# Moving the copy, the turn and the scaling of y around the start of the next block (graph heat diffusion with layer norm, 8 cores)

## Chip, cores, metric

One Trainium2 chip, all eight cores, each working alone on its own 512 of the 4096 rows of the result; nothing is exchanged between them. The metric is device time in microseconds of the slowest core, median over runs. Before: 259.15 us (three runs, 258.14 to 259.23).

## What is computed

```python
coefs = jnp.exp(-evals * t_eff)[:, None]          # 4096 numbers
x_spec = jnp.einsum('nk,nc->kc', adj, x)          # adj.T @ x
out = jnp.einsum('nk,kc->nc', adj, coefs * x_spec)
x = _layernorm(x + out, axis=-1)
```

adj is 4096 x 4096 and x is 4096 x 128, both fp32. The kernel computes the first product, x_spec, whole on every core (so every core reads all 64 MB of adj), and of the second product only the core's own 512 rows.

## The kernel before

**Tiles.** The columns of adj are cut into nine blocks: 256, seven times 512, 256. For a block, TensorE sums x^T @ adj[:, block] over all 4096 rows into one bank of PSUM, `y_ps`, which has two banks so that the next block can begin at once. adj arrives as 64 loads of 1 MB (`raw`, ten slots, SyncE's queue), and each load is worked off in chunks, mostly 128 x 1024, which is two tiles of 128 rows. There are 142 chunks; the blocks begin at chunks 0, 16, 36, 52, 68, 84, 100, 116 and 132, so that a full block has 16 chunks of 1024 (the second has 20, as its first ones are narrower).

**fp32 as two halves.** Each chunk is split: ScalarE writes the rounded part `a_hi` (`split_high`, L293), VectorE the remainder `a_lo = raw - a_hi` (`split_low`, L366), each into one of 7 buffers. TensorE does six matmuls on a chunk: four with `a_hi` (L444 with x_hi, L445 with x_lo) and then two with `a_lo` (L448).

**After a block.** Its y (128 x width) is finished once its last chunk is done. Four steps follow: ScalarE copies it to SBUF (`copy_y`, L307); TensorE turns it, four transposes (`turn_y`, L479); VectorE scales it by the coefficients (`scale_y`, L383) into `s_sb`; ScalarE and VectorE split that into s_hi (`spectrum_high`, L314) and s_lo (`spectrum_low`, L390). Then TensorE adds the block's part of the second product (`second_product`, L486, L487, L490), three matmuls for each 128 columns. This needs the core's own rows turned, which is the work of `turn` (L469), from one load of each block (`own_load`), and of `evict_high` and `evict_low` (L300, L371).

**Order.** Each engine runs its instructions in the order in which they are written. That order is made by hand: `plan()` (L94 to L119) gives for every chunk c which of these steps stand beside it. TensorE does the chunk and then its steps (L496 to L508). ScalarE and VectorE run ahead by AHEAD = 4: in round c they first split chunk c + 4 and then do the steps of c (L316 to L336 and L393 to L407). With `after` the first chunk of the next block, a middle block (the second to the seventh, b = 1 to 6) has had `copy_y` at after + 2, `turn_y` at after + 3, `scale` at after + 6, `high` and `low` at after + 7, and the second products at after + 11 to after + 14. The turns of the own rows are at after + 10 to after + 13.

**Waits.** `split_high(h)` waits for its load and for chunk h - 7 to be done by TensorE, as that frees its buffer (L289 to L292). `copy_y(b)` waits until the last chunk of b is done (L303), `turn_y(b)` until y is copied (L474), `scale_y(b)` until y is turned (L376), `spectrum_high(b)` until it is scaled (L310), `spectrum_low(b)` until s_hi is there (L389). SyncE issues load l once `a_lo` of load l - 10 has been made (L258), and after a load with own rows also once these are turned (L261).

```python
316            for c in range(-AHEAD, CHUNKS):
317                h = c + AHEAD
321                    split_high(h)
331                for kt in beside["evict"].get(c, []):
332                    evict_high(kt)
333                for b in beside["copy_y"].get(c, []):
334                    copy_y(b)
335                for b in beside["high"].get(c, []):
336                    spectrum_high(b)
```

Of the kernel before, what the change touches and what calls it, by code (L numbers as in the profile page):

```python
# [36 lines left out]
LAST = BLOCKS - 1  # L37
# [45 lines left out]
def own_load(b):  # L83
    return FIRST_LOAD[b] + OWN_AT[b]
# [9 lines left out]
def plan():  # L94

    beside = {name: {} for name in ("turn", "evict", "copy_y", "turn_y", "scale", "high", "low", "second")}

    def add(name, c, what):
        beside[name].setdefault(c, []).append(what)

    for b in range(BLOCKS):
        after, tiles = FIRST_CHUNK[b + 1], WIDTHS[b] // P
        own = CHUNKS_THROUGH[own_load(b)]
        for j in range(tiles):
            add("turn", own + j, FIRST_KT[b] + j)
            add("evict", own + j + 3, FIRST_KT[b] + j)
        if b == LAST:
            continue

        copy, scale, second = (-1, 1, 7) if b == 0 else (2, 5, 8) if b == LAST - 1 else (2, 6, 11)  # L110
        add("copy_y", after + copy, b)
        add("turn_y", after + 3, b)
        add("scale", after + scale, b)
        add("high", after + scale + 1, b)
        add("low", after + scale + 1, b)
        for j in range(tiles):
            if b < LAST - 1 or j < 2:
                add("second", after + second + j, FIRST_KT[b] + j)
    return beside  # L119


def heat_layernorm(nc, x, adj, evals, t, out):
    beside = plan()

    with ExitStack() as ctx:
# [427 lines left out]
```

## Time and profile before

| | |
|---|---|
| median of 3 runs | 259.15 us (258.14 to 259.23) |
| profiled execution: its own time | 258.29 us |
| its span, slowest core (core 2) | 256.7 us |
| spans of cores 0 to 7 | 250.4, 255.7, 256.7, 256.4, 254.2, 253.7, 254.1, 252.8 us |
| TensorE matmul busy | 233.7 us (91%) |
| VectorE busy | 192.3 us (75%) |
| ScalarE busy | 168.5 us (66%) |
| DMA moved | 69.75 MB, mean 272 GB/s |

The span runs from the first to the last instruction of a core; 1.6 us of the execution's time lies around it. A busy TensorE is one with a matmul under way; since matmuls overlap, the distance from one start to the next tells its pace, not the duration shown.

### The profile page before, as it was taken

What the parts mean: (1) busy time and instruction counts of PE and PEld (TensorE: products, weight loads), DVE (VectorE), ACT (ScalarE), POOL (GpSimd) and SP (SyncE); (2) the same over time, 40 slices, a digit from 0 to 9 for tenths busy, and PEclk for the clock granted to TensorE, in tenths of its full rate; (3) what the DMA queues carried; (4) which work ended last, traced back from release to release, by engine and by line L of the source; (5) the groups of instructions that cost most, each with busy time, mean ns of one, the idle gap of its engine ahead of it and who ended that gap; (6) DMA issues with size and microseconds to landing.
All of it is one profiled execution on the core that took longest, in us unless ns stands there. A gap on an engine that the chain in (4) does not pass through costs nothing.

```text
span 256.7 us, 4013 instructions; the slowest of 8 cores (250.4 to 256.7 us)
## 1 busy us (share of the span) xinstructions
PE 233.7 (91%) x1152; PEld 190.9 (74%) x1152; DVE 192.3 (75%) x215; ACT 168.5 (66%) x210; POOL 1.9 (1%) x8
## 2 busy tenths in 40 slices
PE   4599967799959999999999999999999999999971
PEld 2487744568748888888888888888888888889950
DVE  1377856477998898988799779986898699965313
ACT  2379666466876787777777667866787578755112
POOL 2000000000000000000000000000000000000000
PEclk9799999999979999999999999999999999999998
DMA  6999999999999999999999999998999899600001
GB/s 86 281 272 239 293 267 342 325 341 347 338 347 340 345 340 343 345 338 324 346 311 350 306 315 296 342 347 267 313 317 351 286 281 315 223 0 4 0 0 45
DMA packets 14053, 69.75 MB, mean 272 GB/s; under 512 B 1600, under 2 KB 1872, under 8 KB 6992
## 3 DMA queue, kind: packets, MB, share of 16 engines
q1 hardware_dynamic: 13824, 69.34, 83.2%
q8 instruction: 11, 0.18, 0.4%
q0 software_dynamic: 64, 0.02, 0.2%
q10 hardware_dynamic: 144, 0.13, 0.2%
q14 instruction: 10, 0.08, 0.1%
HBM read 69.22 MB, written 0.26 MB: 271 GB/s over the span
## 4 chain that ended last, share of the span: by engine, by line
PE 70%; DMA 16%; SPq 8%; issue 2%; ACT 1%; DVE 1%; ACTq 0%; DVEq 0%
PE y_ps L444 19%; PE y_ps L448 19%; PE y_ps L445 18%; DMA raw<-adj 16%; SPq L245 5%; PE turn_ps L469 4%; SPq L250 3%; PE o_ps L486 3%; PE o_ps L490 3%; PE o_ps L487 3%; PE yt_ps L479 2%; ACT a_hi L293 1%; DVE a_lo L366 0%; ACT y_sb L347 0%; DVE stats L412 0%
## 5 line engine op out<-in xcount | busy, mean ns | idle before, releaser
L366 DVE TENSOR_TENSOR a_lo<-raw,a_hi 128x1024 fp32r<-128x1024 f32 (+1 forms) x142 | 156.2, 1118 | 45.0 <-ACT a_hi L293 41.9
L293 ACT ACTIVATE a_hi<-raw 128x1024 fp32r<-128x1024 f32 (+1 forms) x142 | 136.1, 973 | 65.0 <-PE y_ps L448 38.1
L444 PE MATMUL y_ps<-a_hi,x_hi 128*128 128x512 f32 (+1 forms) x288 | 108.3, 382 | 9.9 <-ACT a_hi L293 9.5
L445 PE MATMUL y_ps<-a_hi,x_lo 128*128 128x512 f32 (+1 forms) x288 | 105.0, 370 | 0.0
L448 PE MATMUL y_ps<-a_lo,x_hi 128*128 128x512 f32 (+1 forms) x288 | 84.1, 375 | 0.8 <-DVE a_lo L366 0.5
L444 PEld LDWEIGHTS y_ps<-a_hi,x_hi 128*128 128x128 f32 x288 | 55.2, 192 | 22.6 <-issue 14.0
L448 PEld LDWEIGHTS y_ps<-a_lo,x_hi 128*128 128x128 f32 x288 | 51.8, 191 | 13.9 <-issue 4.7
L445 PEld LDWEIGHTS y_ps<-a_hi,x_lo 128*128 128x128 f32 x288 | 55.4, 192 | 8.5
L371 DVE TENSOR_TENSOR at_lo<-turn_ps,at_hi 128x512 fp32r<-128x512 f32 x32 | 21.9, 684 | 0.0
L300 ACT ACTIVATE at_hi<-turn_ps 128x512 fp32r<-128x512 f32 x32 | 18.6, 580 | 1.3 <-PE turn_ps L469 1.3
L469 PE MATMUL turn_ps<-ident,raw 128*128 128x128 f32 x128 | 19.2, 272 | 0.0
L469 PEld LDWEIGHTS turn_ps<-ident,raw 128*128 128x128 f32 x128 | 15.9, 140 | 3.8
L486 PE MATMUL o_ps<-at_hi,s_hi 128*128 128x512 f32 x32 | 14.1, 442 | 1.5 <-ACT s_hi L314 1.5
L487 PE MATMUL o_ps<-at_lo,s_hi 128*128 128x512 f32 x32 | 12.5, 392 | 0.0
L490 PE MATMUL o_ps<-at_hi,s_lo 128*128 128x512 f32 x32 | 12.3, 394 | 0.0
L383 DVE TENSOR_TENSOR s_sb<-yt_ps,coef 128x512 f32<-128x512 f32 (+1 forms) x9 | 5.6, 626 | 7.3 <-PE yt_ps L479 7.3
L314 ACT ACTIVATE s_hi<-s_sb 128x512 fp32r<-128x512 f32 (+1 forms) x9 | 5.3, 584 | 6.2 <-DVE s_sb L383 6.2
L360 DVE TENSOR_TENSOR x_lo<-raw,x_hi 128x512 fp32r<-128x512 f32 x8 | 5.5, 688 | 4.1 <-ACT x_hi L285 4.1
L307 ACT ACTIVATE y_sb<-y_ps 128x512 f32<-128x512 f32 (+1 forms) x9 | 4.8, 532 | 4.9 <-PE y_ps L448 4.9
L479 PE MATMUL yt_ps<-ident,y_sb 128*128 128x128 f32 x32 | 5.2, 284 | 2.9 <-ACT y_sb L307 2.9
L486 PEld LDWEIGHTS o_ps<-at_hi,s_hi 128*128 128x128 f32 x32 | 6.1, 189 | 2.2 <-issue 1.7
L479 PEld LDWEIGHTS yt_ps<-ident,y_sb 128*128 128x128 f32 x32 | 4.0, 142 | 4.2 <-issue 3.3
(38 smaller groups left out, 51.1 us busy)
## 6 DMA issues: line engine op xcount, KB each, us to landing
raw<-adj SPq DMA_DIRECT2D x55, 1024.0 KB, 21.4
raw<-adj SPq DMA_DIRECT2D x28, 256.0 KB, 8.5
raw<-x SPq DMA_DIRECT2D x8, 256.0 KB, 7.7
raw<-adj SPq DMA_DIRECT2D x4, 512.0 KB, 13.0
out<-y_sb SPq DMA_DIRECT2D x1, 128.0 KB, 1.9
out<-y_sb ACTq DMA_DIRECT2D x1, 128.0 KB, 2.0
evals_sb<-evals POOLq DMA_DIRECT2D x1, 16.0 KB, 6.1
t_sb<-t POOLq DMA_DIRECT2D x1, 0.5 KB, 7.8
```

What stands on the lines that cost most here:

```text
L293: act.activation(split_chunk(a_hi, c), raw_chunk(c), ACT.Copy).then_inc(a_hi_ready, 1)
L300: act.activation(at_hi[:, kt % TURNED], turn_ps[:, kt % OT], ACT.Copy).then_inc(at_hi_ready, 1)
L366: dve.tensor_tensor(split_chunk(a_lo, c), raw_chunk(c), split_chunk(a_hi, c).bitcast(F32), ALU.subtract).then_inc(a_lo_ready, 1)
L371: dve.tensor_tensor(at_lo[:, kt % TURNED], turn_ps[:, kt % OT], at_hi[:, kt % TURNED].bitcast(F32), ALU.subtract).then_inc(at_lo_ready, 1)
L444: pe.matmul(y, x_hi[:, n], hi[:, columns], start=c == FIRST_CHUNK[b] and i == 0, stop=False)
L445: pe.matmul(y, x_lo[:, n], hi[:, columns], start=False, stop=False)
L448: last = pe.matmul(y, x_hi[:, n], lo[:, columns], start=False, stop=c == FIRST_CHUNK[b + 1] - 1 and i == len(tiles) - 1)
L469: last = pe.transpose(turn_ps[:, kt % OT, u * P:(u + 1) * P], raw[:, own_load(b) % RAW, start:start + P], ident[:])
L479: last = pe.transpose(yt_ps[:, j * C:(j + 1) * C], y_sb[:, j * P:(j + 1) * P], ident[:])
L486: pe.matmul(o_ps[:], spectrum(s_hi, kt), at_hi[:, kt % TURNED], start=False, stop=False)
L487: pe.matmul(o_ps[:], spectrum(s_hi, kt), at_lo[:, kt % TURNED], start=False, stop=False)
L490: pe.matmul(o_ps[:], spectrum(s_lo, kt), at_hi[:, kt % TURNED], start=False, stop=kt == KT - 1).then_inc(second_done, 1)
```

## The change

In `plan()`, for the blocks b = 1 to 6, the copy of y stands beside chunk after + 0 and not after + 2, the turn beside after + 5 and not after + 3, the scaling beside after + 4 and not after + 6; the splits of s follow the scaling by one chunk, as before, and so move from after + 7 to after + 5. The first block and the eighth keep their numbers, the last has none. No instruction is added or removed.

```diff
-        copy, scale, second = (-1, 1, 7) if b == 0 else (2, 5, 8) if b == LAST - 1 else (2, 6, 11)
+        copy, turn, scale, second = (-1, 3, 1, 7) if b == 0 else (2, 3, 5, 8) if b == LAST - 1 else (0, 5, 4, 11)
         add("copy_y", after + copy, b)
-        add("turn_y", after + 3, b)
+        add("turn_y", after + turn, b)
         add("scale", after + scale, b)
         add("high", after + scale + 1, b)
         add("low", after + scale + 1, b)
```

## Rows read from the trace of the kernel before

**Rows 1.** The page, busy time of the engines, and the span in 40 slices:

```profile
PE 233.7 (91%) x1152; PEld 190.9 (74%) x1152; DVE 192.3 (75%) x215; ACT 168.5 (66%) x210; POOL 1.9 (1%) x8
...
PEclk9799999999979999999999999999999999999998
DMA  6999999999999999999999999998999899600001
```

**Rows 2.** Core 2 by stretches: length, busy time of each engine, granted clock, DMA:

```profile
40.00:62.00 22.00, 18.99 (x86) 13.68 (x84) 14.30 (x13) 12.20 (x12) 0.00 (x0) 1.00 1.00 342
...
70.30:74.00 3.70, 0.76 (x6) 0.59 (x5) 3.70 (x4) 3.04 (x4) 0.00 (x0) 0.96 0.99 343
74.00:76.70 2.70, 2.70 (x8) 2.13 (x7) 2.08 (x3) 1.91 (x3) 0.00 (x0) 0.50 0.99 346
```

```profile
98.00:125.00 27.00, 27.00 (x131) 22.34 (x130) 22.88 (x23) 19.70 (x24) 0.00 (x0) 1.00 0.98 341
```

**Rows 3.** Waits of TensorE, total us, times, longest: cores 2, 3, 0:

```profile
PE yt_ps L479 <- ACT y_sb L307: 2.9, 1, 2.9
```

```profile
PE yt_ps L479 <- ACT y_sb L307: 3.0, 1, 3.0
```

```profile
PE yt_ps L479 <- ACT y_sb L307: 1.2, 1, 1.2
```

**Rows 4.** ScalarE in order of time, core 2, around chunk 36 + 4:

```profile
68.51 1.06 ACT L293 ACTIVATE a_hi<-raw 128x1024 fp32r<-128x1024 f32 x1
69.48 0.57 ACT L300 ACTIVATE at_hi<-turn_ps 128x512 fp32r<-128x512 f32 x1
69.95 1.05 ACT L293 ACTIVATE a_hi<-raw 128x1024 fp32r<-128x1024 f32 x1
71.65 1.06 ACT L293 ACTIVATE a_hi<-raw 128x1024 fp32r<-128x1024 f32 x1 [0.66 <-DMA raw<-adj]
72.62 0.58 ACT L307 ACTIVATE y_sb<-y_ps 128x512 f32<-128x512 f32 x1
73.09 1.05 ACT L293 ACTIVATE a_hi<-raw 128x1024 fp32r<-128x1024 f32 x1
74.94 2.00 ACT L293 ACTIVATE a_hi<-raw 128x1024 fp32r<-128x1024 f32 x2 [0.79 <-DMA raw<-adj]
78.12 2.01 ACT L293 ACTIVATE a_hi<-raw 128x1024 fp32r<-128x1024 f32 x2 [1.17 <-DMA raw<-adj]
```

**Rows 5.** TensorE in order of time, core 2:

```profile
69.80 0.70 PE L448 MATMUL y_ps<-a_lo,x_hi 128*128 128x512 f32 x2
73.44 0.90 PE L479 MATMUL yt_ps<-ident,y_sb 128*128 128x128 f32 x4 [2.94 <-ACT y_sb L307]
74.00 0.78 PE L444 MATMUL y_ps<-a_hi,x_hi 128*128 128x512 f32 x1
```

```profile
83.71 0.39 PE L444 MATMUL y_ps<-a_hi,x_hi 128*128 128x512 f32 x1
...
85.08 0.60 PE L469 MATMUL turn_ps<-ident,raw 128*128 128x128 f32 x4
85.43 0.48 PE L444 MATMUL y_ps<-a_hi,x_hi 128*128 128x512 f32 x1
```

**Rows 6.** VectorE in order of time, core 2:

```profile
70.17 1.22 DVE L366 TENSOR_TENSOR a_lo<-raw,a_hi 128x1024 fp32r<-128x1024 f32 x1
71.30 0.69 DVE L371 TENSOR_TENSOR at_lo<-turn_ps,at_hi 128x512 fp32r<-128x512 f32 x1
71.91 3.57 DVE L366 TENSOR_TENSOR a_lo<-raw,a_hi 128x1024 fp32r<-128x1024 f32 x3
76.10 2.36 DVE L366 TENSOR_TENSOR a_lo<-raw,a_hi 128x1024 fp32r<-128x1024 f32 x2 [0.62 <-ACT a_hi L293]
```

**Rows 7.** The fourth block's end (after = 68): ScalarE, VectorE and TensorE, core 2:

```profile
121.59 1.06 ACT L293 ACTIVATE a_hi<-raw 128x1024 fp32r<-128x1024 f32 x1 [0.96 <-PE y_ps L448]
```

```profile
131.38 0.69 DVE L383 TENSOR_TENSOR s_sb<-yt_ps,coef 128x512 f32<-128x512 f32 x1
```

```profile
128.81 0.60 PE L479 MATMUL yt_ps<-ident,y_sb 128*128 128x128 f32 x4
```

```profile
137.46 0.39 PE L444 MATMUL y_ps<-a_hi,x_hi 128*128 128x512 f32 x1
```

**Rows 8.** DMA issues on the page, median us to landing, and a wait of SyncE's queue:

```profile
raw<-adj SPq DMA_DIRECT2D x55, 1024.0 KB, 21.4
```

```profile
SPq L261 <- PE turn_ps L469: 87.1, 6, 16.2
```

## The prediction

> **What bounds the kernel now.** I read the page first. TensorE is busy for 91% of the span, VectorE and ScalarE for 75% and 66%, and the DMA row stands at 9 nearly everywhere up to slice 35 [rows 1]. Two limits thus lie close together, and the question is which holds where. The stretches tell: from 40 to 62 us TensorE has 18.99 us of matmul in 22.00 and stands for 3.0 us, with the DMA engines full at 342 GB/s; from 98 to 125 us it has 27.00 in 27.00 [rows 2]. So the early blocks wait for data and the later ones for TensorE alone. In that late part nothing on ScalarE or VectorE can save time; it can only cost some, by starving TensorE. A change of order gains only where TensorE still stands.
>
> There is one such place. The clock row has a 7 in slice 12, in the middle of the work [rows 1]; the stretch 70.30 to 74.00 has only 0.76 us of matmul, and the 2.70 us after it run at a granted clock of 0.50, the lower of the two levels [rows 2]. The waits name the cause: TensorE's first transpose of y waited 2.9 us for ScalarE's copy, once in the whole run [rows 3]. Core 3 has the same with 3.0 us, core 0 with 1.2 [rows 3]. It is the end of the second block (after = 36). In ScalarE's order the copy (72.62) comes behind the split of chunk 42 (71.65), and that split waited for its load to land [rows 4]. So a finished y, needed by TensorE, was queued behind data that had not come. From 74 us on TensorE is never idle before the last blocks, so what is saved here should reach the end.
>
> **The change, part by part.**
>
> *The wait on the copy.* In the new order the copy follows the split of chunk 40 and the eviction at 69.48: it would run at about 70.0 to 70.6 [rows 4]. TensorE asks for it only after chunk 41. Chunk 41's own split is behind the copy in ScalarE's order, so this wait can't occur again in any middle block. What it costs today: the last pair of chunk 39 starts at 69.80, and its second matmul and the next chunk follow by 0.55, so chunk 40 would start at 70.35. It started at 74.00, after four transposes worth 0.35 (85.08 to 85.43 is the same count) [rows 5]. That is 3.3 us of standing. A chunk takes six matmul starts, 1.36 us at full clock (83.71 to the turn at 85.08 is 1.37 [rows 5]); chunks 40 and 41, starting at 74.00 in the slow stretch, reached chunk 42 only at 78.27 (counted back from chunk 47's start, over one turn and five chunks: 85.43 - 0.35 - 5 x 1.36 = 78.28 [rows 5]), so 4.27 where 2.72 would do, a loss of 1.55. Ceiling of the gain: 3.3 + 1.55 = 4.85 us.
>
> *What the data allow instead.* Without the wait TensorE runs into the limit of arriving data, so I replay chunks 40 to 47 on core 2 with the rows' times. I take 0.2 us from an engine's end to the matmul that waited for it (72.62 + 0.58 = 73.20 to 73.44 is 0.24 [rows 4, 5]).
> - Chunk 40 starts at 70.35 and needs a_lo after four matmuls, at 71.25; VectorE ends it at 71.39 [rows 6], so 71.6: wait 0.35. Chunk 41 starts at 72.05, needs a_lo at 72.95; it ends at 71.91 + 1.22 = 73.13 [rows 6], so 73.3: wait 0.35. ScalarE's split of 41 is pushed by the copy from 69.95 to 70.6 and ends at 71.65, in time for VectorE's 71.91 [rows 4, 6].
> - The turn at 73.75, chunk 42 at 74.1, chunk 43 at 75.45, chunk 44 at 76.8, chunk 45 at 78.15. a_lo of 42, 43 and 44 ends at about 74.3, 75.5 and 77.3 [rows 6], each before it is needed.
> - The scaling now comes right behind a_lo of chunk 44, at 77.3, and ends at 77.9 (0.6 from start to start). VectorE makes a_lo of 45 by 79.1: needed at 79.05, so 79.3 and a wait of 0.25. ScalarE, having split 45, waits for the scaling, splits s to 78.65 and then chunk 46, to 79.65 and not from 78.12 [rows 4]. VectorE does s_lo to 79.7 and a_lo of 46 to 80.95. Chunk 46 can start at 79.85 (0.1 lost), needs a_lo at 80.75 and gets it at 81.2 (0.45 lost). Then the turn, and chunk 47 at 81.65 + 0.35 = 82.0.
>
> New waits come to 1.5 us and 4.85 - 1.5 = 3.35. Directly: chunk 47 started at 85.43 [rows 5], now at 82.0, 3.4 us earlier. From there TensorE is the bound: 16 chunks take it 27.0 us with their turns and second products, and the loads of the same stretch come at 341 GB/s, 8 x 1.05 MB in 24.6 us [rows 2]. The lead of the data grows by 2.4 us each block, and the 3.4 us are kept.
>
> *The copy's new wait, blocks b = 3 to 6.* Where TensorE is the bound, ScalarE runs up to 7 chunks ahead and comes to the copy before the block is done. In the fourth block (after = 68) it would have started the split of chunk 73 at 121.59, when TensorE had finished chunk 66 [rows 7]; now it stands behind the copy, which waits for chunk 67. That is done when chunk 68 starts, four chunks before the turn at 128.81: 128.81 - 4 x 1.36 = 123.4 [rows 7]. So the copy runs from about 123.6 and the split from 124.2, 2.6 us late. Queued behind it are the splits 74 to 76. They take 1.0 us against TensorE's 1.36, and TensorE is then at chunk 68, with five chunks split: cost nothing.
>
> *The scaling's new wait, same blocks.* This is the serious part. The scaling stands in VectorE's queue behind a_lo of chunk after + 8, but the turn comes after chunk after + 5. In the fourth block, TensorE would end the turn at about 132.1 (chunks 72 and 73 from 128.81 [rows 7]), and VectorE, through with a_lo of chunk 76 by 130.1 (125.3, when a_hi of 73 is there, and four times 1.2), stands for it 2 us, ScalarE with it; in the later ones, where no load is late, about 4 us. When the turn ends TensorE has a_lo of three chunks in hand (74, 75, 76: 4.1 us). VectorE then needs scaling 0.6, a_lo of 77 1.2, s_lo 0.65, a_lo of 78 1.2: chunk 77 is ready at about 134.0 and needed at 137.0, chunk 78 at 135.9 and needed at 137.46 + 0.9 = 138.4 [rows 7]. The least reserve is 2.5 us. So both edits cost nothing, covered by the 7 buffers; if the cover were gone, each of the four blocks would pay its lack in full. Block b = 2 lies between: its loads come so late that VectorE hardly stands.
>
> *The transfers.* SyncE's queue issues by a_lo, so the late a_lo of 73 delays the issue of the load in that slot by some 2.2 us. A load needs 21.4 us from issue to landing, which is seven loads in flight, and later ones wait for the turns of the own rows anyway, 87.1 us in 6 waits [rows 8]. Nothing is lost as long as the queue never runs dry, and with 2.4 us of lead gained per block it may lose that much. The turn's four transposes are moved on TensorE, not multiplied: zero.
>
> **Sum.** The profiled execution has 258.29 us, 256.7 of span and 1.6 around it; less 3.4 it would be 254.9. It lies 0.86 under the median of 259.15, so the forecast for the median is 255.8. Core 3, second in span, has the same wait (3.0 us [rows 3]), so it doesn't hold the time up; core 0, with 1.2 us to gain, was shorter by 6 us.
>
> **Rivals.**
> *The data were late anyway.* The wait at 71 to 73 us only hid that chunks 42 to 46 had not come. The DMA engines are full there, which speaks for it. Against it, the loads for chunks 42, 44 and 46 are there at 71.65, 74.94 and 78.12 [rows 4], while TensorE took chunk 46 only at 83.71 [rows 5]. It would need loads 3 us later than these. Gain 0 to 1.3 us: 258.5. Chance 0.10.
> *The clock drops all the same.* The one wait becomes five waits of 0.1 to 0.45 us. If these too bring the low clock, the loss of 1.55 us comes back: 257.3. In the rows, 3.0 us of idle pieces in 22 us went with a granted clock of 1.00 [rows 2]. Chance 0.07. The Trainium skill, "TensorE: Matmul & The Clock Gate", section on a second failure mode, says that frequent short idles between groups of matmuls can make the clock swing between its levels; by that rule this rival would be the forecast, and the rows of 40 to 62 us disagree with it.
> *Slower: VectorE held too long.* Place: chunks after + 9 and after + 10 in the blocks b = 3 to 6, behind the scaling. TensorE would run out of a_lo. It decides once each of the four blocks stands over 0.85 us (3.4 / 4); since my reserve is 2.5 us, VectorE must come 3.4 us later than worked out. With 1.5 us each: 255.8 + 6.0 = 261.8. Against it speaks the reserve; for it that VectorE has just 23 us of work in 27 and can recover only slowly [rows 2]. Chance 0.05.
> *The change does less than it says* because the copy at after + 0 is held by the load of chunk 40. Even then TensorE can't want it before chunk 41 is there, so it is only a form of the first rival.
>
> **Numbers.** Forecast 0.78. About 0.5% (1.3 us) is what a measurement of this kernel can tell from no change; faster means under 257.85. Faster: 0.78 + 0.07 and nothing of the others: 0.85. Same 0.10, slower 0.05. The range starts at 254.2, the ceiling of 4.85 with no new wait, and ends at 258.0, which takes in the clock rival and a gain of only 1.2 us, as core 0's wait had it, leaving the rest out.
>
> **What would show it.** In the new profile the wait of L479 on L307 is gone from TensorE's waits, and slice 12's clock is a 9. TensorE shows pieces of waiting for L293 or L366 between 70 and 82 us, under 2 us in sum, and none later. ScalarE's copy waits for TensorE about 2 us in the four later blocks, VectorE's scaling for L479 some 2 to 4 us in each, near 14 in all. I'm wrong if TensorE waits for L366 after 100 us (third rival), if L444 waits 3 us or more near 75 us (first), or if the clock falls there (second).

## The result, and the profile after

The changed kernel takes 254.75 us (median of 4 runs, 254.26 to 255.01) against 258.64 before (4 runs, 257.56 to 259.23). The ratio is 0.9876 with a 95% interval of 0.9834 to 0.9918: 3.2 us faster, between 2.1 and 4.3. The bare medians differ by 3.9. The profiled execution has 254.26 us and a span of 252.7 on core 2, which was the slowest core before too.

The page of the changed kernel, busy time and the 40 slices (answering to [rows 1]):

```profile
PE 231.8 (92%) x1152; PEld 190.7 (75%) x1152; DVE 188.4 (75%) x215; ACT 163.2 (65%) x210; POOL 1.9 (1%) x8
...
PEclk9999999999999999999999999999999999999996
```

The 7 in slice 12 is gone. Slice 2 lost its 7 too, but that isn't due to the change: up to slice 9 (57 us) stretches at the lower clock come and go between cores and between executions of one kernel; the last section shows one.

TensorE's waits on core 2, all of them (source, total us, times, longest), where [rows 3] had 2.9 us of L479 on L307:

```profile
PE y_ps L444 <- ACT a_hi L293: 10.5, 6, 5.9
PE yt_ps L495 <- DVE at_hi L354: 1.9, 1, 1.9
PE o_ps L486 <- ACT s_hi L314: 1.5, 1, 1.5
PE turn_ps L516 <- ACT s_sb L341: 0.6, 1, 0.6
PE y_ps L448 <- DVE a_lo L366: 0.5, 3, 0.2
PE y_ps L444 <- DVE x_lo L360: 0.2, 1, 0.2
```

None of these lies between 60 and 241 us. The order of ScalarE around the end of the second block, core 2 (answering to [rows 4]); x3 and x2 are merged splits:

```profile
68.52 1.06 ACT L293 ACTIVATE a_hi<-raw 128x1024 fp32r<-128x1024 f32 x1
69.47 0.60 ACT L300 ACTIVATE at_hi<-turn_ps 128x512 fp32r<-128x512 f32 x1
69.95 0.61 ACT L307 ACTIVATE y_sb<-y_ps 128x512 f32<-128x512 f32 x1
70.42 3.15 ACT L293 ACTIVATE a_hi<-raw 128x1024 fp32r<-128x1024 f32 x3
74.36 2.01 ACT L293 ACTIVATE a_hi<-raw 128x1024 fp32r<-128x1024 f32 x2 [0.78 <-DMA raw<-adj]
77.44 0.64 ACT L314 ACTIVATE s_hi<-s_sb 128x512 fp32r<-128x512 f32 x1 [1.08 <-DVE s_sb L383]
77.98 1.99 ACT L293 ACTIVATE a_hi<-raw 128x1024 fp32r<-128x1024 f32 x2
```

The copy runs at 69.95, 2.67 us sooner, and no longer behind the split of chunk 42. The last two rows show the price of the scaling's move: the split of chunk 46 stands behind that of s. TensorE over the same time (answering to [rows 5]), chunks 40 to 42 and then chunk 46's turn and the start of chunk 47:

```profile
70.53 0.39 PE L444 MATMUL y_ps<-a_hi,x_hi 128*128 128x512 f32 x1
...
71.22 0.39 PE L445 MATMUL y_ps<-a_hi,x_lo 128*128 128x512 f32 x1
71.66 0.70 PE L448 MATMUL y_ps<-a_lo,x_hi 128*128 128x512 f32 x2
...
72.88 0.39 PE L445 MATMUL y_ps<-a_hi,x_lo 128*128 128x512 f32 x1
73.39 0.70 PE L448 MATMUL y_ps<-a_lo,x_hi 128*128 128x512 f32 x2
73.93 0.60 PE L479 MATMUL yt_ps<-ident,y_sb 128*128 128x128 f32 x4
74.28 0.47 PE L444 MATMUL y_ps<-a_hi,x_hi 128*128 128x512 f32 x1
```

```profile
81.20 0.60 PE L469 MATMUL turn_ps<-ident,raw 128*128 128x128 f32 x4
81.55 0.48 PE L444 MATMUL y_ps<-a_hi,x_hi 128*128 128x512 f32 x1
```

From one start to the next is 0.23 us where nothing is missing. From 71.22 to 71.66 and from 72.88 to 73.39 it is 0.44 and 0.51: two waits for a_lo of 0.2 and 0.3 us, too short to appear in the list of waits, since the modelled end of a matmul covers them. Chunk 47 starts at 81.55, against 85.43 before. From there to the last instruction it is 252.7 - 81.55 = 171.15 us, and before it was 256.7 - 85.43 = 171.27. So the whole gain is made before chunk 47, and the time behind it is the same.

That is so although the other engines wait much more. After 100 us, on core 2:

```profile
ACT s_hi L314 <- DVE s_sb L383: 18.6, 6, 4.2
DVE a_lo L366 <- ACT a_hi L293: 11.6, 11, 2.3
DVE s_sb L383 <- PE yt_ps L479: 10.9, 6, 2.4
ACT y_sb L307 <- PE y_ps L448: 9.2, 4, 3.1
```

**Three measures for all runs.** Arrival of the loads differs between cores and runs (in the profile before, the load of chunk 46 lands between 73.1 and 78.0 us on the eight cores), which blurs differences of 1 us in the time of the slowest core. So for each profile three distances are read on all eight cores and their median is given. The *lag* is from the landing of the load with chunk 46 (the DMA record in the trace) to TensorE's start on chunk 47; it takes in what the second block's end costs, but also how far TensorE was behind its data before that. The *stretch* is from the start of TensorE's last matmul on chunk 39, just ahead of the old place of the turn, to the same start of chunk 47; on a core where TensorE nowhere stands and the clock is full it is 10.6 us, so that what is above is standing and slow clock. The *rest* is from the start of chunk 47 to the end of the core's span.

| kernel | copy, turn, scaling at after + | ratio to before (95%) | lag | stretch | rest |
|---|---|---|---|---|---|
| before | 2, 3, 6 | | 7.44 | 15.08 | 171.2 |
| the change | 0, 5, 4 | 0.9876 (0.9834 to 0.9918) | 4.00 | 11.24 | 171.2 |
| the change, once more | 0, 5, 4 | 0.9869 (0.9836 to 0.9901) | 4.15 | 11.51 | 171.3 |
| copy alone | 0, 3, 6 | 0.9877 (0.9845 to 0.9909) | 3.60 | 11.23 | 171.2 |
| turn alone | 2, 5, 6 | 0.9874 (0.9842 to 0.9906) | 3.66 | 11.34 | 171.3 |
| scaling alone | 2, 3, 4 | 1.0007 (0.9976 to 1.0038) | 6.27 | 13.57 | 171.2 |
| copy half way | 1, 3, 6 | 0.9869 (0.9839 to 0.9899) | 4.57 | 11.91 | 171.2 |
| change without the scaling | 0, 5, 6 | 0.9853 (0.9818 to 0.9888) | 3.84 | 11.27 | 171.2 |
| second block alone | 0, 5, 4 in b = 1 | 0.9924 (0.9889 to 0.9959) | 4.13 | 11.89 | 171.3 |
| all but the second block | 0, 5, 4 in b = 2 to 6 | 1.0012 (0.9984 to 1.0040) | 7.49 | 15.09 | 171.2 |
| turn at 7 | 0, 7, 4 | 1.0041 (1.0014 to 1.0068) | 4.60 | 12.00 | 174.9 |
| turn at 8 | 0, 8, 4 | 1.0391 (1.0340 to 1.0443) | 5.82 | 13.39 | 181.6 |
| copy at 4 | 4, 3, 6 | 1.0177 (1.0133 to 1.0220) | 11.03 | 18.64 | 171.3 |

### The profile page after: what moved, and what is told of

Same layout as the page of the kernel before. It is cut to its first block, busy times and chain, and to the rows that moved or that the text cites. A ratio compares the mean times of both kernels' runs of the same rounds, so it can differ in the third digit from the quotient of the medians.

```text
span 252.7 us, 4013 instructions; the slowest of 8 cores (248.5 to 252.7 us)
## 1 busy us (share of the span) xinstructions
PE 231.8 (92%) x1152; PEld 190.7 (75%) x1152; DVE 188.4 (75%) x215; ACT 163.2 (65%) x210; POOL 1.9 (1%) x8
## 4 chain that ended last, share of the span: by engine, by line
PE 76%; DMA 14%; SPq 3%; ACT 2%; DVE 2%; issue 2%; DVEq 0%; ACTq 0%
PE y_ps L448 21%; PE y_ps L444 20%; PE y_ps L445 20%; DMA raw<-adj 14%; PE turn_ps L469 5%; PE o_ps L486 3%; PE o_ps L490 3%; PE o_ps L487 3%; SPq L245 2%; SPq L250 1%; PE yt_ps L479 1%; DVE a_lo L366 1%; ACT a_hi L293 1%; PE o_ps L456 0%; ACT y_sb L347 0%
## 5 line engine op out<-in xcount | busy, mean ns | idle before, releaser
L366 DVE TENSOR_TENSOR a_lo<-raw,a_hi 128x1024 fp32r<-128x1024 f32 (+1 forms) x142 | 153.2, 1116 | 33.5 <-ACT a_hi L293 32.4
L293 ACT ACTIVATE a_hi<-raw 128x1024 fp32r<-128x1024 f32 (+1 forms) x142 | 131.2, 968 | 39.8 <-DMA raw<-adj 31.9
L307 ACT ACTIVATE y_sb<-y_ps 128x512 f32<-128x512 f32 (+1 forms) x9 | 4.9, 547 | 14.1 <-PE y_ps L448 14.1
L490 PEld LDWEIGHTS o_ps<-at_hi,s_lo 128*128 128x128 f32 x32 | 6.0, 188 | 1.3
L390 DVE TENSOR_TENSOR s_lo<-s_sb,s_hi 128x512 fp32r<-128x512 f32 (+1 forms) x9 | 5.6, 628 | 1.1 <-ACT s_hi L314 1.0
```

The costliest lines, as they stand in the source:

```text
L293: act.activation(split_chunk(a_hi, c), raw_chunk(c), ACT.Copy).then_inc(a_hi_ready, 1)
L366: dve.tensor_tensor(split_chunk(a_lo, c), raw_chunk(c), split_chunk(a_hi, c).bitcast(F32), ALU.subtract).then_inc(a_lo_ready, 1)
L490: pe.matmul(o_ps[:], spectrum(s_lo, kt), at_hi[:, kt % TURNED], start=False, stop=kt == KT - 1).then_inc(second_done, 1)
```

## The experiments

All of them compute the whole result and differ from the kernel before in the three places alone.

### Which of the three edits

```diff
-        copy, scale, second = (-1, 1, 7) if b == 0 else (2, 5, 8) if b == LAST - 1 else (2, 6, 11)
-            add("turn_y", after + 3, b)
+        copy, turn, scale, second = (-1, 3, 1, 7) if b == 0 else (2, 3, 5, 8) if b == LAST - 1 else (0, 3, 6, 11)
+        add("turn_y", after + turn, b)
```

This is the copy alone. The turn alone ends in `(2, 5, 6, 11)` and the scaling alone in `(2, 3, 4, 11)`; all later kernels differ in this line only.

Copy alone: 

> Only the copy of y moves (after + 0); turn stays at after + 3, scaling at after + 6. My theory: the copy behind a late load is the whole story, so this part alone brings the gain. TensorE asks for y at 70.35, the copy ends at 70.6, a wait of 0.2 to 0.5 us and no low clock; 3.4 to 4.0 us faster than before, like the full change (3.9). Rival, that the later turn is needed too because the copy at the block's end still comes late: a wait of over 1 us on L307 stays and the gain is under 2 us.

Turn alone: 

> Only the turn moves (after + 5); copy stays at after + 2, behind the split that waited for its load, and scaling at after + 6. My theory: the copy ends at 73.2 as before, but TensorE asks for y only at 73.75, having worked on chunks 40 and 41, so the wait is gone all the same: 3.2 to 4.0 us faster. The two edits are then two cures for one wait, not two halves. Rival, that only the copy's move counts: 0 to 1 us faster.

Scaling alone: 

> Only the scaling and the splits of s move (after + 4, after + 5). My theory: nothing that TensorE waits for changes, the 2.9 us wait and the clock at 0.50 stay: within 0.5 us of before. Rival, that the earlier scaling brings part of the gain by getting s ready sooner: 1 us faster or more.

Each of the first two gives the whole gain by itself, 1.23% and 1.26%, and the third nothing. With the copy alone, the slowest core's only wait of TensorE between 60 and 241 us was this (on the others it was 0 to 0.6 us):

```profile
PE yt_ps L479 <- ACT y_sb L307: 0.2, 1, 0.2
```

With the turn alone the copy is as late as ever, behind a split that waited for its load (ScalarE, core 4), but TensorE comes for it only 1.1 us after its end (second fence):

```profile
73.59 1.06 ACT L293 ACTIVATE a_hi<-raw 128x1024 fp32r<-128x1024 f32 x1 [0.29 <-DMA raw<-adj]
74.56 0.58 ACT L307 ACTIVATE y_sb<-y_ps 128x512 f32<-128x512 f32 x1
```

```profile
76.22 0.60 PE L479 MATMUL yt_ps<-ident,y_sb 128*128 128x128 f32 x4
```

So they are two cures for one wait. The rival of the first run (a wait of over 1 us stays) and that of the second (only the copy counts) fall. With the scaling alone the wait was 2.8 us on the slowest core, as expected. That the clock would fall with it was expected too and held on three of the eight cores only (3, 4 and 6), not on the slowest; before, it fell on six. This is most of why the lag of 6.27 is lower than 7.44; the last section comes back to it.

### Which block

```diff
+        copy, turn, scale, second = (-1, 3, 1, 7) if b == 0 else (2, 3, 5, 8) if b == LAST - 1 else (0, 5, 4, 11) if b == 1 else (2, 3, 6, 11)
+        copy, turn, scale, second = (-1, 3, 1, 7) if b == 0 else (2, 3, 5, 8) if b == LAST - 1 else (2, 3, 6, 11) if b == 1 else (0, 5, 4, 11)
```

Second block alone: 

> The whole change, but in the second block (b = 1) alone; b = 2 to 6 keep the old places. My theory: the whole gain is made there: 3.4 to 4.2 us faster than before, equal to the full change within 0.5 us. Rival, that the other five blocks give or cost part of it: over 1 us away from the full change's 3.9.

All but the second: 

> The whole change in the blocks b = 2 to 6, the old places in the second block (b = 1). My theory: no gain, as the wait of 2.9 us and the slow clock at 71 to 77 us stay; and no cost, since the 7 buffers cover the holds of ScalarE and VectorE: within 0.5 us of before, from chunk 47 to the end the same 171.2 us. Rival, that the later blocks gave the part that the run with the second block alone lacked (1.8 us against 3.9): 1 to 2 us faster than before.

The first ratio, 0.9924, is 2.0 us where the whole change has 3.2 to 3.4, and would have spoken for the rival. But the second run shows no gain at all in the other blocks (1.0012), and the lag of the first is 4.13, as with the whole change. A late load doesn't explain the difference: in that profile the slowest core's load of chunk 46 landed at 79.32 us, in that of the change at 77.44, but at 80.73 when the change was measured again and kept its whole gain. One thing was seen that makes a part of it. In the third block, which keeps the old places there, TensorE now works so close behind the data that the same wait shows again, on cores 0, 2 and 3 (0.3, 0.5 and 0.8 us; here core 3, waits of 90 to 110 us):

```profile
PE yt_ps L479 <- ACT y_sb L307: 0.8, 1, 0.8
```

The rest was 172.2 us on that core, 171.9 on core 2 and 171.6 on core 0, the slowest: 0.4 to 1 us more than 171.2. I had expected equality with the change within 0.5 us; the times lie 1.2 to 1.4 us apart (the intervals overlap), in the lag it held. The third block's edit has a small worth of its own once the second block's wait is gone. It was 0.4 us on the slowest core of this execution; what makes the remaining 0.9 us, or whether it is more than scatter, stays open.

### How far the cover reaches

```diff
+        copy, turn, scale, second = (-1, 3, 1, 7) if b == 0 else (2, 3, 5, 8) if b == LAST - 1 else (0, 7, 4, 11)
+        copy, turn, scale, second = (-1, 3, 1, 7) if b == 0 else (2, 3, 5, 8) if b == LAST - 1 else (0, 8, 4, 11)
```

Turn at 7: 

> The full change with the turn two chunks later still (after + 7, scaling still at after + 4), so that VectorE stands 2.7 us longer in each block that TensorE bounds. My theory: the reserve at a_lo of chunk after + 10, 2.2 us in the profile of the changed kernel, is overdrawn by 0.5 us in four or five blocks: 2 to 2.5 us slower than the changed kernel, some 1.5 us faster than before, with waits of L448 on L366 near 0.5 us each after 100 us. Rival, that VectorE catches up unseen: equal to the changed kernel. Rival, that every hold is paid in full: 2.7 us in each of four blocks, 11 us slower than the changed kernel.

Turn at 8: 

> As the run before, with the turn at after + 8, the last place at which the order can still run. My theory: TensorE has no a_lo left when the turn ends and waits 1.3 us for that of after + 9 and 0.6 us for that of after + 10, 1.9 us in each of four to five blocks: 7.5 to 9.5 us slower than the changed kernel, 4 to 6 slower than before, with the clock at 1.00 (each wait is below the 2.5 us before which a low clock was seen). Rival, that the clock drops too, 1.5 us a block more: 14 to 17 us slower than the changed kernel.

Both lose what the theory names, and more than it said. At 7, the rest grew by 3.7 us on every core, and with the lag the loss against the change is 4.3 to 4.5 us where I had 2 to 2.5. VectorE on core 1, with its wait for the turn that starts at 105.89:

```profile
106.73 0.69 DVE L383 TENSOR_TENSOR s_sb<-yt_ps,coef 128x512 f32<-128x512 f32 x1 [3.25 <-PE yt_ps L479]
107.34 1.22 DVE L366 TENSOR_TENSOR a_lo<-raw,a_hi 128x1024 fp32r<-128x1024 f32 x1
108.67 0.69 DVE L390 TENSOR_TENSOR s_lo<-s_sb,s_hi 128x512 fp32r<-128x512 f32 x1
109.28 3.49 DVE L366 TENSOR_TENSOR a_lo<-raw,a_hi 128x1024 fp32r<-128x1024 f32 x3
```

TensorE turned to the next chunk at 106.24, 0.5 us before the scaling began; I had reckoned with 0.1 to 0.2. So each of the five blocks behind chunk 47 lacks 0.73 us and not 0.5, and the second block 0.6. At 8, TensorE (core 5) stood in the third block like this, and alike in each of the six:

```profile
114.11 0.70 PE L448 MATMUL y_ps<-a_lo,x_hi 128*128 128x512 f32 x2 [1.29 <-DVE a_lo L366]
...
115.48 0.39 PE L445 MATMUL y_ps<-a_hi,x_lo 128*128 128x512 f32 x1
116.06 0.70 PE L448 MATMUL y_ps<-a_lo,x_hi 128*128 128x512 f32 x2 [0.19 <-DVE a_lo L366]
```

The waits are near those expected, 1.3 us for chunk after + 9 and 0.35 (115.48 + 0.23 to 116.06) for after + 10, where I had 0.6. The rest grew by 10.4 us, 2.1 in each of five blocks where I had 1.9, and the lag by 1.8 in the second, together 12.2; the times give 13.4 to 13.6, and the last 1.2 us are not accounted for. I had counted four to five blocks and there are six. The granted clock was 1.00 from 100 to 240 us on all eight cores, so the rival with the clock falls. The rival that VectorE catches up unseen falls too, and so does that of paying every hold in full: between the change and the turn at 7 VectorE is held 2.7 us longer in each block, and TensorE loses 0.73.

### What the wait itself costs

```diff
+        copy, turn, scale, second = (-1, 3, 1, 7) if b == 0 else (2, 3, 5, 8) if b == LAST - 1 else (1, 3, 6, 11)
+        copy, turn, scale, second = (-1, 3, 1, 7) if b == 0 else (2, 3, 5, 8) if b == LAST - 1 else (4, 3, 6, 11)
```

Copy half way: 

> The copy one chunk earlier than in the old order (after + 1), turn at after + 3, scaling at after + 6: the copy now stands behind the split of chunk 41, whose load is there, and no more behind that of 42. My theory: a wait of 1.0 to 1.5 us stays, the clock keeps 1.00, and the wait is almost all made up before chunk 46, since TensorE would have waited for data anyway: 2.9 to 3.6 us faster than before. Rival, that each us of waiting costs a us: 1.7 to 2 us faster; rival, that the low clock comes with it: under 1.5 us faster.

Copy at 4: 

> The old order with the copy two chunks later (after + 4, turn at after + 3, scaling at after + 6): in the second block it then stands behind the split of chunk 44, whose load lands 3.3 us after that of chunk 42. My theory: the wait of the turn grows from 2.9 to 6.2 us, and time with it one for one: 3 to 4.5 us slower than before. Rival, that the data were late anyway and the wait hides it: under 1 us slower.

Half way, the copy stands behind the split of chunk 41. Six cores waited 1.1 to 1.6 us, here the slowest, with its clock from 66 to 84 us:

```profile
PE yt_ps L479 <- ACT y_sb L307: 1.1, 1, 1.1
```

```profile
66.00:84.00 18.00, 16.87 (x79) 13.73 (x78) 16.94 (x19) 14.30 (x18) 0.00 (x0) 1.00 1.00 339
```

The clock stayed and the time fell by 3.4 us, both as my theory had it, but its reason holds only in part. I had said that the wait would be almost all made up before chunk 46, as TensorE would have waited for data in its place. The stretch on the six cores that waited is 11.9 to 12.4 us, and 11.2 with the copy alone: 0.7 us more for a wait of 1.1. So about two thirds of this wait are paid, and one third falls where TensorE would have stood for a_lo. (The lag has 1.0 us more than with the copy alone, but it can't be read as the price of the wait: cores 3 and 7 didn't wait at all and have lags of 4.62 and 4.38, their TensorE being late already after 3.4 us at the lower clock from 50.3 and 50.4 us on.) What made the gain is 1.6 us less of waiting than before (medians over the cores 1.14 and 2.76) and the low clock avoided; 0.7 us is no more than the intervals of the times can show. The rival that each microsecond costs one expected 1.7 to 2 us of gain, which was too low because it left the clock out.

At 4, the waits were 5.4 to 6.5 us, 3.3 more than before in the median, and the lag grew by 3.6; time rose by 4.6 us (3.5 to 5.7). The rival (under 1 us, the data being late anyway) falls. The clock shows on the slowest core, 78 to 84 us:

```profile
78.00:84.00 6.00, 5.99 (x20) 4.94 (x21) 4.74 (x5) 3.79 (x5) 0.00 (x0) 0.63 0.98 326
```

Here 6.0 us at 0.63 lose 2.2 us, where before it was 1.55. From 3 us of waiting to 6, each further one is paid about one for one, the slower clock included.

### The scaling's own part

```diff
+        copy, turn, scale, second = (-1, 3, 1, 7) if b == 0 else (2, 3, 5, 8) if b == LAST - 1 else (0, 5, 6, 11)
```

> Copy at after + 0 and turn at after + 5 as in the change, but scaling at its old place, after + 6. My theory: the scaling's move is the one part that costs: in the second block it pushes a_hi of chunk 46 by 0.5 us, and later it makes VectorE stand behind the turn. With the old place chunk 47 starts 3.6 us after the load of chunk 46 has landed and not 4.0: 0.3 to 0.5 us faster than the full change, and VectorE's waits for L479 after 100 us fall from 10.9 us to under 2. Rival: the scaling's place makes no difference, equal to the full change within 0.1 us at chunk 47.

The change once more, beside it: 

> The changed kernel once more, beside the others of this call. My theory: 3.2 to 4.2 us faster than before; chunk 47 starts 3.8 to 4.3 us after the landing of chunk 46's load. Rival, that the 3.9 us of the first measurement was partly luck with the loads of the slowest core: under 2.5 us faster.

The lag is 3.84 against 4.15 for the change measured beside it, and 3.60 and 3.66 with the copy or turn alone. The order is as expected, though 0.24 us more than the 3.6 that I gave, and it is small beside the spread over the cores of one profile (3.57 to 4.51 with the scaling kept). Clearer is where TensorE stands: between chunk 44 and chunk 47 it missed up to 0.56 us with the change, 0.33 in the median core, and with the scaling kept nothing on six of eight cores. VectorE's wait for the turn after 100 us fell to what it was before the change:

```profile
DVE s_sb L383 <- PE yt_ps L479: 0.9, 1, 0.9
```

In time the two can't be told apart (0.9853 and 0.9869, intervals overlapping), so this kernel beats the one before, but isn't shown to beat the change. The changed kernel repeated its gain.

## The prediction, point by point

**What bounds where.** Right. The wait on the copy was the place where TensorE stood and an order could mend it; from chunk 47 on the rest stays 171.2 us through every run that keeps the cover.

**The size.** I gave 3.4 us; the ratio says 3.2 (2.1 to 4.3), and 3.4 in the second measurement. The forecast of 255.8 us compares with a median of 254.75, inside the range. The replay had chunk 47 at 82.0 and it came at 81.55. It had new waits of 1.5 us, and the profile after shows 0.5: those at chunks 40 and 41 are there, 0.2 and 0.3 us where I had 0.35 each, those at 45 and 46 are not on this core (on five others they came to 0.1 to 0.6 us together); the loads of chunks 44 and 46 landed 0.6 and 0.5 us earlier in this execution (74.22 and 77.44 by the DMA records, against 74.80 and 77.98). The median lag fell by 3.44.

**The three edits.** This is the step that the prediction had wrong, though the time didn't depend on it: it named the copy's place as the cure and treated the turn's move as free. What I missed: the turn's move alone mends the wait too. It follows from my own replay, where the copy of the old order ends at 73.20 [rows 4, 5] and TensorE is through with chunk 41 at 73.75, but I didn't draw the line. The cost that I gave to the scaling's move, 0.1 and 0.45 us at chunk 46, was measured as 0.15 and 0.33 us in the median core of the two profiles of the change.

**The holds in the later blocks.** That they cost nothing was right, and the reserve of 2.5 us was near: in the sixth block of the profile after, a_lo of chunk 110 ends at 185.9 and is used at 188.12, a reserve of 2.2. The size of the hold was wrong: I said that VectorE would stand about 4 us in the later blocks and near 14 in the four. It was 2.3 and three times 2.4, so 9.6 us; the 10.9 of the list take in 0.5 of the third block and 0.9 of the last, which was there before. I had worked out the 4 us without the copy's hold, which stands one step ahead of it in the prediction. By the rows of the fifth block on core 2, a_lo of chunk after + 8 ended 5.4 us after TensorE had begun the block before the change (150.24 to 155.61) and 6.6 us after it (146.30 to 152.90): the copy's hold makes the splits late, so VectorE comes to the scaling 1.2 us later and stands that much less. The two waits overlap. ScalarE's wait at the copy, forecast as about 2 us in each of the four, was 0.4, 2.7, 3.1 and 3.1.

**The rivals.** *The data were late anyway*: in a small part. The ceiling of 4.85 us was core 2's; there chunk 47 came 3.9 us sooner, 0.5 of it by the earlier load, and 0.5 us of waiting for a_lo were left. Over the cores the stretch fell from 15.1 to 11.2 us, with 10.6 as its floor: of 4.5 us that could be had, 3.8 were. Of 1.1 us of wait with the copy half way 0.7 were paid, and 3.3 us more of it with the copy at 4 lengthened the stretch and the lag by 3.6. *The clock drops all the same*: not there. From 66 to 84 us it stayed at 1.00 on all cores of every kernel without the old wait or a longer one. But the ground that the prediction gave was thin: it read 40 to 62 us on core 2 alone, and in the same profile cores 0 and 7 fell to the lower level at 48.9 and 48.0 us, after single waits for a_hi of 1.65 and 1.5 us. The Trainium skill ("TensorE: Matmul & The Clock Gate", section "A second HAM failure mode: psum-queue depth-cycling") says that frequent short idles between groups of matmuls can make the clock swing. The falls in these early blocks agree with it; core 2 from 40 to 62 us doesn't, and neither does the turn at 8, where waits of 1.3 and 0.2 us came back every 29 us at 1.00, though that is hardly frequent. *Slower*: its mechanism is real and lies two chunks away. With the turn at 7 the kernel loses the whole gain and is 0.4% slower than before.

## What to carry to other kernels

An instruction on the way of the bound engine shouldn't stand, in its own engine's order, behind one that waits for a transfer: where it stands by chunk count matters only through what the instruction ahead of it waits for. Ask of such a wait two things, what it holds and what would be late if it were gone; here 4.85 us of loss that the slowest core showed held 3.4 us of gain, and either end of the wait could be moved to get it. And when a helper engine is made to wait for the bound engine, count the buffers between them at the end of the wait, step by step: five chunks late was free, seven cost 0.7 us a block, eight 2.1.

## What was not expected of the hardware

**The clock after a wait isn't a matter of its length alone.** Two cores of one run, the scaling alone, TensorE waiting 2.80 us on core 4 and 2.82 on core 5, from 66 to 84 us; first core 4, then core 5:

```profile
66.00:84.00 18.00, 15.08 (x62) 11.55 (x61) 16.46 (x17) 13.70 (x16) 0.00 (x0) 0.91 0.99 341
```

```profile
66.00:84.00 18.00, 15.18 (x69) 12.16 (x68) 17.35 (x19) 14.79 (x18) 0.00 (x0) 1.00 1.01 343
```

Core 5 kept 2.4 GHz, core 4 had 3.4 us at 1.2 GHz, and their stretches are 13.6 and 15.2 us: the low clock by itself cost 1.6 us, as the prediction had it (1.55). In the run with all but the second block, cores 1 and 7 kept it after 2.6 and 2.7 us, while in the kernel before core 4 fell after 2.5; no wait of up to 2.0 us at this place was followed by the lower level. Earlier in the kernel shorter ones were. Here is core 5 of the changed kernel, the matmul that ends a wait of 1.85 us for a_hi and then the 3.4 us from 48.5 us on:

```profile
48.09 0.47 PE L444 MATMUL y_ps<-a_hi,x_hi 128*128 128x512 f32 x1 [1.85 <-ACT a_hi L293]
```

```profile
48.50:51.90 3.40, 3.40 (x10) 2.53 (x9) 2.57 (x3) 2.22 (x3) 0.00 (x0) 0.50 0.96 333
```

From 30 to 60 us, on the eight cores of all thirteen profiles, TensorE had 69 waits of 1.4 to 2.1 us, and after 28 of them the lower level began within 4 us. So "below the 2.5 us before which a low clock was seen", as the expectation for the turn at 8 says, was too sure. In the three kernels with the old wait (before, scaling alone, all but the second block) the lag is 5.5 to 6.3 us on cores that kept the clock and 6.9 to 8.7 on those that didn't, so of the 3.4 us roughly 1.4 to 1.6 are the clock's and 2 the standing's. What decides between two equal waits stays open. It wasn't tried to hold the wait and change only what TensorE did ahead of it.

**From the turn to the scaling's start.** From the start of the next chunk's first matmul, which I had taken as the turn's end, it is 0.5 us in every block (106.24 to 106.73). Counted as I had counted between ScalarE and TensorE, from the end that the profile shows (105.89 + 0.60 = 106.49), it is 0.24 us, the same as there. The ends of matmuls are modelled and reach into the next one's time, so the two counts must not be mixed; doing it made about half of what the turn at 7 cost beyond the estimate.
